# The last image's output taken chunk by chunk in the projection's banks, with later spreads and statistics in between

### What does this kernel compute?

```python
qkv = jnp.einsum('oc,bchw->bohw', w_qkv, x)
qkv_ms = jnp.concatenate([qkv, _aggreg(qkv, w_dw, w_pw)], axis=1)   # 5x5 depthwise and grouped 1x1
q, k = relu(qkv[:, :, :8]), relu(qkv[:, :, 8:16]); v = qkv[:, :, 16:]
v1 = jnp.concatenate([v, jnp.ones_like(v[:, :, :1])], axis=2)
vk = jnp.einsum('bhdn,bhen->bhde', v1, k)
out = jnp.einsum('bhde,bhen->bhdn', vk, q)
out = out[:, :, :-1] / (out[:, :, -1:] + 1e-15)
out = jnp.einsum('oc,bchw->bohw', w_proj, out)
mean, var = over (batch, height, width) of out, per channel
out = (out - mean) * rsqrt(var + 1e-5) * bn_gamma + bn_beta + residual
```

### What was edited?

For the last image alone, the output matmuls write to the two `pj` banks of the projection, which has ended, in place of `tr` and `cv`. TensorE's order becomes: spreads of chunks 0 and 1, last denominators, and then, for each chunk, its output followed by the four spreads of the chunk two further on. An output waits only for its own chunk's multiplications. As there are two banks in place of four, an output's bank waits for the copy of the bank two before it. VectorE's order becomes: the multiplications of chunk c + 2, then the statistics of chunk c. The numbers of matmuls, multiplications, copies and statistics stay as they were.

```diff
--- before.py
+++ after.py
@@ -637,8 +637,10 @@
 
             return (cv if i is last_image and k % 4 >= 2 else tr)[:, k % 2]
 
-        def y_bank(k):
-
+        def y_bank(i, k):
+
+            if i is last_image:
+                return pj[:, k % 2]
             return (cv if k % 4 < 2 else tr)[:, k % 2]
 
         def shares(groups, first, last):
@@ -887,17 +889,22 @@
             def output(i, chunks, u):
 
 
-                pe.wait_ge(bc_freed, 4 * NCH * (i + 1))
-                if u is not None:
+                if u is None:
+                    pe.wait_ge(bc_freed, 4 * NCH * i + 4 * (chunks[-1] + 1))
+                    pe.wait_ge(pj_freed, NIMG * NU * NG)
+                else:
+                    pe.wait_ge(bc_freed, 4 * NCH * (i + 1))
                     pe.wait_ge(tr_freed, (i + 1) * NTR + (DG if u < 2 else 2 * DG))
                     pe.wait_ge(cv_freed, (i + 1) * (NU * NG) + (u + 1) * NG)
                 for c in chunks:
                     for m in range(CT):
                         k = 2 * c + m
-                        if c >= chunks[0] + 2:
+                        if u is None and c:
+                            pe.wait_ge(y_freed, 2 * NCH * i + k - 1)
+                        if u is not None and c >= chunks[0] + 2:
                             pe.wait_ge(y_freed, 2 * NCH * i + k - 3)
                         for j in range(4):
-                            mm = nc.tensor.matmul(y_bank(k)[:, :CHUNK], mt[:, j, m * P:(m + 1) * P],
+                            mm = nc.tensor.matmul(y_bank(i, k)[:, :CHUNK], mt[:, j, m * P:(m + 1) * P],
                                                   q[:, j, c * CHUNK:(c + 1) * CHUNK], start=(j == 0), stop=(j == 3))
                         mm.then_inc(y_filled, 1)
 
@@ -959,8 +966,10 @@
             denominators(last_image, 1)
             spread_out(last_image, range(8))
             denominators(last_image, 2)
-            spread_out(last_image, range(8, 4 * NCH))
-            output(last_image, range(NCH), None)
+            for c in range(NCH):
+                output(last_image, [c], None)
+                if c + 2 < NCH:
+                    spread_out(last_image, range(4 * c + 8, 4 * c + 12))
 
         @block.scalar
         def _(act):
@@ -1055,7 +1064,7 @@
                     for m in range(CT):
 
                         act.wait_ge(y_filled, 2 * NCH * i + 2 * c + 2)
-                        nc.scalar.copy(q[:, 2 + m, c * CHUNK:(c + 1) * CHUNK], y_bank(2 * c + m)[:, :CHUNK]
+                        nc.scalar.copy(q[:, 2 + m, c * CHUNK:(c + 1) * CHUNK], y_bank(i, 2 * c + m)[:, :CHUNK]
                                        ).then_inc(y_freed, 1)
 
             def image(i, prev, nxt):
@@ -1311,8 +1320,10 @@
             reciprocals(last_image, 1)
             normalize(last_image, range(8))
             reciprocals(last_image, 2)
-            normalize(last_image, range(8, 4 * NCH))
-            statistics(last_image, range(NCH))
+            for c in range(NCH):
+                if c + 2 < NCH:
+                    normalize(last_image, range(4 * c + 8, 4 * c + 12))
+                statistics(last_image, [c])
 
 
 def phase_out(nc, dram, sem, bnst, q, x1, early, x_again):
```

### What did one profiled run look like?

The page is one execution under the profiler, slowest core; times in us unless marked ns, Lnnn a source line. Parts: engine busy times, 40 slices in busy tenths (PEclk is TensorE's granted clock), DMA queues, the critical chain, the costliest instruction groups (busy, mean ns, idle before and its releaser), DMA issues. The chain is left out here.

```text
span 2212.4 us, 33698 instructions
## 1 busy us (share of the span) xinstructions
PE 2046.7 (93%) x13448; PEld 1510.9 (68%) x13448; DVE 1434.3 (65%) x2066; ACT 867.9 (39%) x1841; POOL 603.4 (27%) x497
## 2 busy tenths in 40 slices
PE   8999999999897999999999999999999999999810
PEld 7898898988865667666666666666766666666500
DVE  6668776687328765958576585775847659480452
ACT  5444544444433423433432342343334235333142
POOL 1233222331133422421432252252233124312000
PEclk9999999999998999999999999999999999999955
DMA  3220222111587865865876685586487568648768
GB/s 126 86 81 6 86 86 86 56 74 44 176 270 265 290 220 194 299 222 174 294 247 219 234 285 211 185 306 236 169 295 267 198 229 286 223 175 291 319 266 374
DMA packets 144475, 450.91 MB, mean 204 GB/s; under 512 B 7744, under 2 KB 106688, under 8 KB 120000
## 3 DMA queue, kind: packets, MB, share of 16 engines
q1 hardware_dynamic: 143168, 429.89, 54.4%
q10 hardware_dynamic: 1152, 18.87, 2.0%
HBM read 273.95 MB, written 174.78 MB: 203 GB/s over the span
## 5 line engine op out<-in xcount | busy, mean ns | idle before, releaser
L792 PE MATMUL cv<-work,wc 128*64 128x288 f32 x4608 | 618.0, 413 | 13.1 <-issue 9.7
L1154 POOL TENSOR_TENSOR wc<-taps 128x512 f32<-128x512 f32 x288 | 367.5, 1305 | 529.8 <-PE cv L792 522.4
L792 PEld LDWEIGHTS cv<-work,wc 128*64 128x64 f32 x4608 | 306.8, 137 | 255.3 <-issue 43.9
L1242 DVE SCALAR_TENSOR_TENSOR spun<-work,spun 128x1152 f32<-128x1152 f32 x240 | 358.7, 1499 | 0.0
L1236 DVE STREAM_SHUFFLE spun<-work 128x1152 f32<-128x1152 f32 x240 | 347.6, 1454 | 0.1
L1016 ACT ACTIVATE work<-cv 128x288 f32<-128x288 f32 x384 | 157.5, 410 | 468.0 <-PE cv L792 464.7
L771 PE MATMUL pj<-x1hi,w1hi 128*128 128x288 f32 x768 | 235.1, 306 | 10.4 <-issue 5.5
L994 ACT COPY work<-pj 128x288 f32<-128x288 f32 x384 | 154.2, 401 | 206.7 <-PE pj L773 206.7
L773 PE MATMUL pj<-x1hi,w1lo 128*128 128x288 f32 x768 | 227.8, 297 | 0.0
L772 PE MATMUL pj<-x1lo,w1hi 128*128 128x288 f32 x768 | 226.8, 295 | 0.0
L420 POOL TENSOR_TENSOR qs<-qs,qrc 128x512 f32<-128x512 f32 x72 | 75.3, 1050 | 402.0 <-DVE qrc L474 402.0
(11 more groups left out here) (129 smaller groups left out, 3433.9 us busy)
## 6 DMA issues: line engine op xcount, KB each, us to landing
work<-scratch_padded SPq DMA_DIRECT2D x48, 1306.0 KB, 6.8
scratch_padded<-work SPq DMA_DIRECT2D x48, 1300.0 KB, 6.7
work<-scratch_padded SPq DMA_DIRECT2D x48, 1299.5 KB, 9.9
scratch_phases<-work SPq DMA_DIRECT2D x96, 576.0 KB, 5.0
work<-scratch_phases SPq DMA_DIRECT2D x64, 576.0 KB, 5.6
x<-scratch_x SPq DMA_DIRECT2D x9, 2304.0 KB, 11.1
scratch_x<-xs SPq DMA_DIRECT2D x8, 2304.0 KB, 6.9
q<-scratch_phases SPq DMA_DIRECT2D x32, 576.0 KB, 5.4
```

The source lines that it names most:

```text
L792: mm = nc.tensor.matmul(cv[64 * b:64 * b + 64, j % 2, :PLANE], wc[:, 2 * j + b, dy].rearrange("p c o -> p (c o)"), window, start=(dy == 0) ...
L1154: op = nc.gpsimd.tensor_tensor(wc[:, blocks, dy], taps[:, u % 2, blocks, 0:DIM].rearrange("p g (c o) -> p g c o", o=1).to_broadcast([P, HB ...
L1242: nc.vector.scalar_tensor_tensor(out=spun[:, t % 2], in0=kc[:, piece], scalar=1.0, in1=spun[:, t % 2], op0=ALU.mult, op1=ALU.mult, accum_o ...
```

### What were the times without the change?

| | |
|---|---|
| time, median of 3 runs | 2213.51 us (2211.61 to 2214.14) |
| profiled execution | 2214.18 us, its span 2212.4 us |
| PE busy | 2046.7 us, 93% |
| DVE busy | 1434.3 us, 65% |
| ACT busy | 867.9 us, 39% |
| POOL busy | 603.4 us, 27% |

### What happened to the run time?

Change in run time: -0.18%.

The changed kernel takes 2210.64 us (median; 2208.16 to 2213.56) against 2214.41 us for the kernel before: a ratio of 0.9982, 95% interval 0.9976 to 0.9989, or 4.0 us less (2.4 to 5.3); the two medians are 3.8 us apart. The forecast was 2208.9 us, in a range of 2207.2 to 2211.0.

What follows compares the result with a forecast made beforehand. One core's dependency chain, with TensorE the limit, was taken to set the time: 2067.80 + 6 x 5.16 + 4 x 1.40 = 2104.4, plus 0.75 of copy, 2105.1 against 2109.9. Forecast 2208.9 us, range 2207.2 to 2211.0.

Steps and rivals of the forecast that it cites:

- The main cause: Before the first output, TensorE's 11.18 us hold 5.6 us of spreads; the rest is waiting for VectorE's multiplications, one low-clock stretch included.
- The start of the outputs: Behind the last denominators: chunk 0 is already normalised and its banks unused, so output starts at 2067.80 instead of 2078.98.
- The period: Output stage: each output takes 5.16 us, four spreads between outputs 1.40 us; TensorE, not VectorE, is the limit throughout.
- The exposed copy: Between outputs 4 and 5, no spread covers the copy out of the two banks: about 0.75 us, partly an estimate.
- The rival of the prediction: Steady fp32 outputs begin at low clock; two chunks cost 2 x 5.16 us, kernel about 2219 us; slower given 0.04.
- The sum: Output stage ends at 2105.1 against 2109.9, 4.8 us less; the tail shifts whole; 4.6 us expected for the kernel.
- the eight changes between spreads and outputs: Refilling TensorE at these changes in the output stage may take a few tenths of a us back.
- A chance of 0.53: Whole kernel: chance of faster by over 0.2%, beside 0.43 for within 0.2% and 0.04 for slower.
- Statistics chunk by chunk: VectorE's new order in the output stage: no gain of its own was counted; VectorE ends the stage as before.

### Why was the prediction right, and which term was mis-sized?

**The main cause.** Before, TensorE waited for VectorE: between its first matmul behind the last denominators and the first output of the last image lay 11.18 us, of which sixteen spreads need only 5.6. The rest was VectorE's pace, as it was busy for 10.76 of the 11.18 us with the last reciprocals (2.55 us) and the multiplications. The change puts outputs, 5.16 us a chunk and needing nothing new, into these waits. The stretch from that first matmul to the last output copy fell from 42.44 to 37.74 us, the same 37.74 in two traces of the changed kernel, and 102.2 us followed it before and after. Moving only the first chunk's output brought 2.95 of these 4.70 us. With the new banks and waits but the old order the stretch took 45.67 us and the kernel 2216.49 us against 2214.36 for the kernel before, so the order is the cause. A small part came with it: the kernel before, with extra matmuls that kept its granted clock at 1.00, took 41.98 us for this stretch, so that 0.46 of the 4.70 us go to the low clock that the new order no longer meets there, and 4.24 us to the waits it fills.

**The start of the outputs.** It was predicted that the first output could start where the third chunk's spreads had, since its chunk is already multiplied and its banks are unused. It did, with no idle time ahead of it.

**The period.** Predicted was one output plus four spreads, 5.16 + 1.40 = 6.56 us; measured were 6.55 to 6.57 us (6.65 for the first). TensorE was the limit up to the last output and VectorE's four multiplications, 0.47 us each, ended well inside an output.

**The exposed copy, a term too small.** Between the last two outputs no spread covers the copy out of the two banks. The prediction estimated 0.75 us for it. Output copies are 6.06 us apart there and 5.16 us where nothing waits, so it costs 0.90 us. With the last output in two free banks the copies were 5.16 us apart and the whole stretch took 36.84 us. The wait itself is needed, as the last output goes to the banks that the copy reads. The Trainium skill, "PSUM — Partial Sum Buffer", section "PSUM bank collisions raise a hardware error", says that the hardware does not hold back one engine from a bank that another is using, so software has to guard it. The trace has the guard, 0.66 us of TensorE's idle time that the copy ends; no run here shows a collision.

**The clock.** The rival of the prediction, steady outputs at the low clock and 2219 us, did not occur: granted clock was 1.00 from 2068 us to the last output, and TensorE had no idle time there but the 0.66 us ahead of the last output. A second reading, that the 11.18 us were long because the clock had fallen to 1.2 GHz, fell too: with extra matmuls in the gaps of the kernel before, the granted clock stayed at 1.00 and 10.71 us were left.

**The sum.** The prediction took 4.8 us off, less a few tenths for refilling TensorE at the eight changes between spreads and outputs, and named 4.6. The trace shows 4.70 in this stretch. That the two are so close is partly luck: the copy cost 0.15 us more than was put in, and the eight changes nothing that the trace shows, as the sixteen spreads with them took 5.58 us where 5.6 had been put in for the spreads alone. The whole kernel became 4.0 us faster, with an interval of 2.4 to 5.3 us that holds both. The forecast of 2208.9 us counted from 2213.51 us, three runs of the kernel before; in twenty it was 2214.41, so about half of the 1.7 us by which 2210.64 lies above the forecast is its starting point. A chance of 0.53 had been given to a gain of over 0.2%; at 0.18%, the ratio came out just on the other side of that line. Ahead of the stretch, the changed kernel's two traces show 13.46 and 13.62 us from the last `mt` copy, where the one trace of before has 13.25. Nothing is ordered differently there. What differs is the work on which the low granted clock falls: first denominators 2.79 us before and 2.17 in the first of the two traces of the changed kernel, then 3.69 and 4.52 us from the first spread to the last denominators. That is 0.62 us less and 0.83 us more, the 0.21 us between the two kernels. Four other traces with the same work there have 12.92 us (new banks, old order) to 13.69 us (last output in free banks), and with the clock held up by extra matmuls it was 12.12 us. So the tenths are the clock's; what decides where it falls is open.

**Statistics chunk by chunk.** The prediction gave this part nothing. With all statistics behind all multiplications the stretch took 37.74 us again and 102.2 us followed, as the eight delayed ones end at 2099.67 us, under the last outputs.

### What carries over to other kernels?

When one engine hands pieces to another and back, look at the last piece of work that depends on nothing still to come and start it in the first wait; one such move gave 2.95 of the 4.70 us here, some 0.46 us of it from the clock. Count what covers each buffer's release in the new order: two banks sufficed while four spreads stood between outputs, and where none stood, 0.90 us came back. An engine's work that ends under the limiting engine's, as the statistics did, can stand in any order.

### What did the runs show of the hardware?

The stretches at the low granted clock fall at different places of the same work. In the kernel before, one lay on the first denominators and one on the chunk 3 spreads. In the changed kernel, whose stretches follow (the granted clock is third from the end), one lay on the first two groups of denominators, the first two lines, and one on spreads of chunks 0 and 1, the last two. The second came behind stretches in which TensorE was busy for 2.47, 2.10 and 1.15 us of 3.

```profile
2056.00:2059.00 3.00, 2.47 (x18) 0.48 (x16) 0.02 (x1) 0.37 (x1) 0.00 (x0) 0.74 0.91 295
2059.00:2062.00 3.00, 2.10 (x16) 0.52 (x16) 2.96 (x2) 0.00 (x0) 0.00 (x0) 0.69 1.09 467
2062.00:2065.00 3.00, 1.15 (x5) 1.18 (x6) 2.97 (x3) 0.51 (x1) 0.99 (x1) 0.88 0.95 402
2065.00:2068.00 3.00, 3.00 (x12) 3.00 (x11) 2.83 (x7) 0.51 (x1) 1.00 (x1) 0.55 1.02 436
```

TensorE is fully busy in the last of these lines and has a granted clock of 0.55: the clock falls behind the idle time, on work that then runs without a gap, and from 2068 us on it is 1.00 again. With extra matmuls in all these gaps it was 1.00 from 2050 to 2112 us. The low clock costs little where another engine sets the pace, 0.47 us of 11.18 here, and may cost more where TensorE does: with extra matmuls in its gaps the kernel before was 1.13 us faster over the 13.25 us ahead of that stretch, its denominators at full clock. No run puts extra matmuls into the changed kernel, so whether the same part of it would shrink too is not shown. The Trainium skill, "TensorE: Matmul & The Clock Gate", section "Part 1: The HAM clock gate", describes the half rate as the state that activity releases and says that the point of transition varies between runs. The traces agree with both: the clock came back while TensorE was busy without a gap, and in the two traces of the changed kernel the same first denominators took 2.17 and 2.33 us.
